# A graph-network kernel: relation rows by 32-row block matmuls in two sets of PSUM banks

### What is the reference?

```python
xn = layernorm(x)                               # no gain, no bias
# relation part: messages per (relation, source), block-diagonal in 8 blocks of 32 channels
agg = segment_sum(xn[src] * edge_weight, edge_type * N + dst)        # reshaped to [8, N, 8, 32]
gnn = einsum('rnbi,rbio->nbo', agg, W.reshape(8, 8, 32, 32))
x = x + gnn + mix(xn)                           # mix: linear attention, layer norm, MLP, layer norm
x = x + experts_top2(layernorm(x))              # 8 experts, hidden size 1024
```

### What was edited?

For a tile the products are now eight matmuls: for each half c of the channels and each block b of 32 channels in it, the 32 rows of block b of the transposed tile against the 32x(8x32) weights of the block, 128x256 out. The four blocks of a half lie on four 32-row strips of TensorE and go to four different banks. There are two sets of four banks, taken in turn by the tiles; the transposes use the first bank of the tile's set. TensorE now issues the matmuls of tile t and then the transposes of tile t + 1. ScalarE copies the transposed tile once, and the matmuls read that copy. Evictions are two of 128x512 on each of ScalarE and VectorE, which put the blocks back in channel order. Normalisation goes tile by tile, five tiles ahead, with the power on GpSimd for each tile; the separate copy of the normalised rows is gone. x is loaded in cuts of 1, 2, 3, 9 and 10 tiles. The relation weights come by ScalarE's queue, and the edge arrays after ScalarE's first copy. Of the other constants all but one are loaded behind the last store, and TensorE and ScalarE wait for all of them before the next stage. The last store has 64 rows.

```diff
 TensorE
-            def turn_next(t, j):
-                pe.wait_ge(xs_ready, t + 1)
-                if not isinstance(t, int) or t >= 2:
-
-                    pe.wait_ge(xT_kept, t - 1 + ONE)
-                    pe.wait_ge(xT_ready, t - 1 + ONE)
+            def turn(t):
+                pe.wait_ge(xn_ready, t + 1)
+                if t >= 2:
+
+                    pe.wait_ge(y0_kept, t - 1)
                 for c in range(CC):
-                    last = pe.transpose(p45[:, bass.ds(t % 2, 1), c * P:(c + 1) * P].rearrange("p o n -> p (o n)"),
-                                        xs[:, j, c * P:(c + 1) * P], ident[:, :])
-                last.then_inc(xs_turned, 1)
-            def message(t, j):
-                pe.wait_ge(xT_ready, t + (1 + ONE))
-                for c, kept, made in ((0, y0_kept, y0_made), (1, y1_kept, y1_made)):
-                    pe.wait_ge(kept, t + ONE)
-                    for b in range(2):
-                        last = pe.matmul(pg[:, 2 * c + b, :], xTs[:, j % LG, c, :],
-                                         wblk[:, c, b * 4:b * 4 + 4, :].rearrange("p r o -> p (r o)"),
-                                         start=True, stop=True)
-                    last.then_inc(made, 1)
+                    last = pe.transpose(yset[t % 2][:, 0, c * P:(c + 1) * P], xn[:, t, c * P:(c + 1) * P], ident[:, :])
+                last.then_inc(xn_turned, 1)
+            def message(t):
+                pe.wait_ge(xT_kept, t + 1)
+                if t >= 2:
+                    pe.wait_ge(y1_kept, t - 1)
+                for c in range(CC):
+                    for b in range(KB):
+                        k = slice(b * HD, (b + 1) * HD)
+                        mm = pe.matmul(yset[t % 2][:, b, c * C:(c + 1) * C], xnT[k, t, c, :], wblk[k, c, :, k],
+                                       start=True, stop=True)
+                        if c == CC - 1 and b % 2:
+                            mm.then_inc((y0_made, y1_made)[b // 2], 1)
+            turn(0)
+            for t in range(NT):
+                message(t)
+                if t + 1 < NT:
+                    turn(t + 1)
...
 ScalarE
+            def turned_kept(t):
+                act.wait_ge(xn_turned, t + 1)
+                act.activation(xnT[:, t].rearrange("p c n -> p (c n)"), yset[t % 2][:, 0, 0:C], ACT.Copy)\
+                   .then_inc(xT_kept, 1)
+            def message(t):
+                j = t % LG
+                act.wait_ge(y0_made, t + 1)
+                if t >= LG:
+                    act.wait_ge(y_stored[j], 16 * (t // LG))
+                y = ys[:, j, :, :].rearrange("p r (c b o) -> p b c r o", c=CC, b=KB)
+                for b in range(2):
+                    kept = act.activation(y[:, b], yset[t % 2][:, b, :].rearrange("p (c r o) -> p c r o", c=CC, r=R), ACT.Copy)
+                kept.then_inc(y0_kept, 1)
+            turned_kept(0)
             act.dma_start(dstrow[:, :], a["dstrow"]).then_inc(edges_loaded, 16)
             for dst, name in ((srcT, "srcT"), (relT, "relT"), (dstT, "dstT"), (ew, "ewT")):
                 act.dma_start(dst[:, :], a[name]).then_inc(edges_loaded, 16)
+            for t in range(NT):
+                if t + 1 < NT:
+                    turned_kept(t + 1)
+                message(t)
+            act.wait_ge(const_loaded, 16 * CONSTS)
...
 SyncE
+            for t in range(NT):
+                j, rows_kept = t % LG, (P if t < NT - 1 else LAST_ROWS)
+                sp.wait_ge(y0_kept, t + 1)
+                sp.wait_ge(y1_kept, t + 1)
+                sp.dma_start(y_v[t * P:t * P + rows_kept], ys[0:rows_kept, j, :, :]).then_inc(y_stored[j], 16)
+            for dst, name in ((wkvT, "wkvT"), (ones, "ones"), (blockmask, "blockmask"), (nodemask, "nodemask"),
+                              (wqT, "wqT"), (vecs, "vecs"), (b1T, "b1T"), (w1T, "w1T"), (w2T, "w2T"),
+                              (wg, "wg"), (bg, "bg"), (eb1T, "eb1T"), (capcol, "capcol"),
+                              (iota8, "iota8"), (padrows, "padrows"), (upper, "upper"), (eb2, "eb2")):
                 sp.dma_start(dst[tuple(slice(None) for _ in a[name].shape)], a[name]).then_inc(const_loaded, 16)
...
 GpSimd
+            def scaled(t):
+                pool.wait_ge(spread0, t + 1)
+                pool.tensor_tensor(var0[:, t:t + 1], mv0[:, t, 1:2], eps[:, :], ALU.add).then_inc(guarded0, 1)
+                pool.wait_ge(guarded0, t + 1)
+                pool.tensor_tensor(rs0[:, t:t + 1], var0[:, t:t + 1], minus_half[:, :], ALU.pow).then_inc(scaled0, 1)
+            for t in range(SCALES_AHEAD):
+                scaled(t)
+            pool.wait_ge(bias_loaded, 16)
+            for t in range(NT):
+                pool.wait_ge(xn_ready, t + 1)
+                pool.tensor_tensor(acc[:, t, :], acc[:, t, :], ln2b[:, :], ALU.add).then_inc(bias_added, 1)
+                if t + SCALES_AHEAD < NT:
+                    scaled(t + SCALES_AHEAD)
...
 VectorE
+            def evict(t):
+                j = t % LG
+                dve.wait_ge(y1_made, t + 1)
+                if t >= LG:
+                    dve.wait_ge(y_stored[j], 16 * (t // LG))
+                y = ys[:, j, :, :].rearrange("p r (c b o) -> p b c r o", c=CC, b=KB)
+                for b in range(2, KB):
+                    kept = dve.tensor_copy(y[:, b], yset[t % 2][:, b, :].rearrange("p (c r o) -> p c r o", c=CC, r=R))
+                kept.then_inc(y1_kept, 1)
+            def early(k):
+                for f, back in ((seen, 0), (spread, 1), (normed, 2)):
+                    if 0 < k - back < NT:
+                        f(k - back)
...
+            for t in range(NT):
+                early(t + AHEAD)
+                evict(t)
+                if t == 2 * LG:
+                    index()
```

More of the change, by code:

```diff
@@ L42 @@
 TOK, WT, EX = C, C + 1, C + 3
-ARENA = 2 * LG * C + LG * C + CC * R * P + LG * R * C
+KB = P // HD
+CONSTS = 17
+LAST_ROWS = 64
+AHEAD = 5
+SCALES_AHEAD = 4
+X_CUTS = (0, 1, 3, 6, 15, 25)
+ARENA = SLOTS * GT * C + 4 * C + CC * (P + 1) + CC * KW + 12 * C + 2 * HEADS + LG * C + 368 + 4 * C + MC * P + 32
 def build(nc, a, out):
+    assert X_CUTS[-1] == NT and (NT - 1) * P + LAST_ROWS >= N
     assert NT == LG * LG and NT % 2 and TAIL == 2 and ROUNDS % 2 == 0
@@ L77, in build @@
         b1T = sb("b1T", [P, CC])
+        wblk = sb("wblk", [P, CC, R, P])
+        ln2b = sb("ln2b", [P, C])
         wqT = sb("wqT", [P, CC, C])
@@ L102, in build @@
         oh = sb("oh", [P, 2, GT, P])
+        st0 = sb("st0", [P, NT, 6])
+        mv0 = sb("mv0", [P, NT, 2])
+        rs0 = sb("rs0", [P, NT])
+        var0 = sb("var0", [P, NT])
+        minus_half = sb("minus_half", [P, 1])
         st = sb("st", [P, LG, 6])
@@ L120, in view @@
             return arena[:, lo:lo + n]
[L122 to L129, removed]
+        ys = view(0, LG * R * C).rearrange("p (j r c) -> p j r c", j=LG, r=R)
+        assert LG * R * C <= ARENA
         ring = view(0, SLOTS * GT * C).rearrange("p (s j c) -> p s j c", s=SLOTS, j=GT)
@@ L187, in build @@
                             flat[:, CC * HID:CC * HID + MC * C].rearrange("p (m f) -> p m f", m=MC)))
[L190 to L194, removed]
+        banks = pb("banks", [P, 8, 512])
+        pg = banks[:, 0:4, :]
+        p45 = banks[:, 4:6, :]
+        p4, p5, p6, p7 = (banks[:, k, :] for k in range(4, 8))
+        yset = [banks[:, 0:4, :], banks[:, 4:8, :]]
         hbank = [pg[:, 0, :], pg[:, 1, :], pg[:, 3, :], p5[:, :]]
-        x_first, x_rest = sem("x_first"), sem("x_rest")
-        msg_w_loaded, vecs_loaded, const_loaded, edges_loaded = (
-            sem("msg_w_loaded"), sem("vecs_loaded"), sem("const_loaded"), sem("edges_loaded"))
+        x_loaded = [sem(f"x_loaded{k}") for k in range(len(X_CUTS) - 1)]
+        msg_w_loaded, bias_loaded, const_loaded, edges_loaded = (
+            sem("msg_w_loaded"), sem("bias_loaded"), sem("const_loaded"), sem("edges_loaded"))
         ranges_stored, ranges_loaded = sem("ranges_stored"), sem("ranges_loaded")
@@ L205, in build @@
                                                             sem("ranges_ready"), sem("zeros_ready"))
-        dve_a = sem("dve_a")
-        xs_ready, xs_turned, xT_kept, xT_ready = sem("xs_ready"), sem("xs_turned"), sem("xT_kept"), sem("xT_ready")
-        xn_kept, bias_added = sem("xn_kept"), sem("bias_added")
+        xn_ready, xn_turned, xT_kept = sem("xn_ready"), sem("xn_turned"), sem("xT_kept")
+        seen0, spread0, guarded0, scaled0 = sem("seen0"), sem("spread0"), sem("guarded0"), sem("scaled0")
+        minus_ready = sem("minus_ready")
+        bias_added = sem("bias_added")
         y0_made, y1_made, y0_kept, y1_kept = sem("y0_made"), sem("y1_made"), sem("y0_kept"), sem("y1_kept")
@@ L291, in _ @@
             x_v = a["x"].rearrange("(t p) c -> p t c", p=P)
[L292 to L301, removed]
-                sp.dma_start(dst[tuple(slice(None) for _ in a[name].shape)], a[name]).then_inc(const_loaded, 16)
@@ L304, in _ @@
[L304 to L313, removed]
```

(125 more changed lines are left out.)

40 lines of the change are left out of this document (6 added, 34 removed).

### What did one profiled run look like?

How to read it: one execution, slowest core, us unless ns; L and a number is a source line. 1 busy time by engine, 2 the same in 40 slices (tenths; PEclk the granted TensorE clock), 3 DMA queues, 4 the chain that set the end, 5 groups by cost and what they waited for, 6 DMA issues and landing times.

```text
span 1126.6 us, 20774 instructions
## 1 busy us (share of the span) xinstructions
PE 956.4 (85%) x4884; PEld 761.0 (68%) x4885; DVE 516.9 (46%) x1777; ACT 358.8 (32%) x806; POOL 547.9 (49%) x562
## 2 busy tenths in 40 slices
PE   6998888887778787888887760999999999999995
PEld 2444455555656565666665650999999999999995
DVE  5743243346665666766777760222222222222221
ACT  3443222222222122212222650334433344333342
POOL 3440777777777777777774376112212222122221
PEclk9999899999898999999999655899999999999998
DMA  9877333333333333333332563123342342422221
GB/s 344 344 265 298 99 105 105 103 107 103 104 106 102 103 104 106 102 102 104 104 104 67 193 223 135 29 44 103 108 112 38 107 112 35 110 38 38 34 37 24
DMA packets 54408, 129.53 MB, mean 115 GB/s; under 512 B 11086, under 2 KB 33998, under 8 KB 48880
## 3 DMA queue, kind: packets, MB, share of 16 engines
q0 software_dynamic: 29200, 65.38, 23.0%
q1 hardware_dynamic: 22192, 46.07, 11.5%
q10 hardware_dynamic: 2992, 17.81, 4.2%
HBM read 84.56 MB, written 44.67 MB: 115 GB/s over the span
## 4 chain that ended last, share of the span: by engine, by line
PE 40%; POOL 34%; issue 17%; DVE 4%; DMA 2%; ACT 1%; ACTq 1%; DVEq 0%; POOLq 0%; SPq 0%
POOL arena L403 32%; PE pg L916 17%; PE pg L909 12%; PE p L909 4%; PE pg L669 3%; PE p L887 1%; POOL acc L363 1%; DVE st L951 1%; PE pg L778 1%; DMA out<-arena,toki 1%; PE pg L858 1%; POOL xn L362 0%; DMA acc<-in_x 0%; ACT arena L579 0%; DMA arena<-rel_messages,idx 0%
## 5 line engine op out<-in xcount | busy, mean ns | idle before, releaser
L403 POOL DMA_INDIRECT arena<-rel_messages,idx x392 | 376.2, 960 | 150.0 <-issue 150.0
L778 PE MATMUL pg<-arena,oh 128*128 128x256 f32 x976 | 257.5, 411 | 91.9 <-DMA arena<-rel_messages,idx 44.5
L778 PEld LDWEIGHTS pg<-arena,oh 128*128 128x128 f32 x976 | 187.4, 201 | 163.6 <-issue 138.6
L430 POOL DMA_INDIRECT out<-arena,toki x55 | 85.5, 1554 | 332.9 <-DVEq L1345 326.6
L632 ACT ACTIVATE arena<-pg,eb1T 128x128 f32<-128x128 f32 x330 | 120.3, 368 | 267.6 <-PE pg L909 231.1
L1058 DVE TENSOR_SCALAR oh<-iota,dstf,ew 128x128 f32 x488 | 141.5, 362 | 97.4 <-PE pg L778 65.3
L916 PE MATMUL pg<-xn,arena 128*128 128x256 f32 x496 | 112.2, 379 | 0.0
L916 PEld LDWEIGHTS pg<-xn,arena 128*128 128x128 f32 x496 | 91.8, 190 | 11.2
L909 PE MATMUL pg<-arena,xn 128*128 128x128 f32 x744 | 96.1, 280 | 2.4 <-ACT arena L632 1.8
L909 PEld LDWEIGHTS pg<-arena,xn 128*128 128x128 f32 x744 | 92.4, 196 | 4.8 <-ACT arena L632 2.4
L669 PE MATMUL pg<-arena 128*128 128x512 f32 x200 | 92.7, 603 | 1.3 <-DVE arena L961 1.2
(11 more groups left out here) (148 smaller groups left out, 1102.6 us busy)
## 6 DMA issues: line engine op xcount, KB each, us to landing
rel_messages<-arena SPq DMA_DIRECT2D x25, 1024.0 KB, 3.9
xn<-in_ew ACTq DMA_DIRECT2D x8, 1024.0 KB, 5.9
xnT<-in_ew ACTq DMA_DIRECT2D x8, 1024.0 KB, 7.1
arena<-expert_rows SPq DMA_DIRECT2D x56, 132.0 KB
arena<-rel_messages,idx POOLq DMA_INDIRECT x392, 2.7
acc<-in_x SPq DMA_DIRECT2D x5, 640.0 KB, 10.6
out<-acc SPq DMA_DIRECT2D x1, 3200.0 KB, 15.3
expert_rows<-padrows SPq DMA_DIRECT2D x8, 132.0 KB, 1.8
```

The costliest lines, as they stand in the source:

```text
L403: pool.indirect_dma_start(out=ring[:, s, j, :], out_offset=None, in_=y_dram[:, :], in_offset=bass.IndirectOffsetOnAxis(ap=idx[:, c:c + 1], ...
L430: pool.indirect_dma_start(out=out[:, :], out_offset=bass.IndirectOffsetOnAxis(ap=toki[:, 0:1], axis=0), in_=yo, in_offset=None, compute_op ...
L778: mm = pe.matmul(pg[:, bass.ds(p % 4, 1), 0:C], oh[:, s % 2, j, :], ring[:, s, j, :], start=(j == 0), stop=(j == GT - 1))
```

### How long did it take before?

| | us |
|---|---|
| median of 3 runs (lowest, highest) | 1127.91 (1127.66, 1129.23) |
| the profiled execution, its own time | 1128.35 |
| its span in the profile | 1126.6 |
| PE (TensorE matmuls) busy over the span | 956.4 |
| POOL (GpSimd) busy over the span | 547.9 |
| first gather issued at | 113.03 |
| granted TensorE clock, mean over the span | 0.936 |

### Faster or slower?

The edit saved 1.5% of the run time.

The kernel takes 1111.12 us (1109.44 to 1112.25) against 1128.22 us for the kernel before: a ratio of 0.9846, 95% interval [0.9829, 0.9863], 17 us less where 25 were predicted. The gain of 1.5% is well clear of the spread of the runs.

What follows compares the result with a forecast made beforehand. TensorE was taken to bound the first stage: first matmul at about 10 us, 25 x 3.0 = 75 us of tiles, a last half store of about 3; gathers 25 us sooner, so 1127.9 - 25 = 1103 us, range 1092 to 1124.

Steps and rivals of the forecast that it cites:

- TensorE bounds the first stage, and the end follows the first gather: First stage up to the first gather at 113.03 us: TensorE-bound; the kernel's end moves with that gather nearly one for one.
- The matmuls of a tile, taken as 1.6 us, between 0.9 of streaming and 2.3 of weight loads: First stage, per tile: four strips streaming together need 0.9 us, 16 weight loads in line 2.3 us; 1.6 us taken.
- the forecast's range: Whole kernel: time predicted at 1103 us, range 1092 to 1124 us.
- Transposes at 0.4 us, copy and hand-offs at 0.8: First stage, per tile: next tile's transposes (0.4 us) and ScalarE's copy with two hand-offs (about 0.8) no longer hidden behind matmuls.
- The sum: First stage: first matmul at about 10 us, 25 x 3.0 = 75 us of tiles, last half store; gathers start near 88 us.
- 3 of a last store: End of the first stage: a last half store of about 3 us instead of 3.88.
- Faster 0.84, the same 0.03: Whole kernel: chances given to the outcome, faster 0.84, same 0.03, slower 0.13.
- Transfers as the next limit, at 2.6 us a tile: First stage: limit just below TensorE's; a store of 1.05 MB at 410 GB/s takes 2.6 us a tile.
- The constants behind the stores cost nothing: Gather stage: TensorE enters some 8 us after the gathers; the ring of six groups should absorb it.
- The way to slower: First stage: strips not streaming together or a falling clock makes a tile about 4.9 us, time 1150 us; slower 0.13.
- The strips not streaming together: First stage, one way to slower: the tile becomes about 3.7 + 0.4 + 0.8 = 4.9 us, the time 1150 us.
- The lower clock: First stage, other way to slower: granted clock falls as TensorE idles in each tile; tile about 4.9 us, time 1150 us.

### Why the prediction held, and which of its steps missed

**Main cause.** The kernel went from 1128.2 to 1111.1 us mainly because a tile of the first stage takes 3.18 us instead of 3.65. The 392 gathers start 14.7 us sooner: 12.8 of it lie in the tiles (25 of 3.65 us against 24 of 3.18 and a last one of 2.16), 2.1 in the first product, which starts at 9.18 us instead of 11.25. The other terms nearly cancel: the tiles were held up for another 4.0 us before (1.3 of it in the first tile, at the lower level of the clock) and for 3.8 after, in a wait for a load, and the last store took 0.5 longer. The gain in the tile needs both halves of the change, the block matmuls and the new order:

| tile, first gather, time (ratio) | full-height matmuls | block matmuls on four strips |
|---|---|---|
| transposes in front | 3.65, 113.0, 1128.2 us (kernel before) | 3.94, 113.0, 1126.8 us (0.997) |
| matmuls in front | 4.39, 126.9, 1139.8 us (1.010) | 3.18, 98.3, 1111.1 us (0.985, the change) |

The upper left cell is the kernel before itself, with one set of banks, banks of their own for the transposes and normalisation in fives; the other three differ from each other in nothing but products, their evictions and order. Full-height matmuls behind the transposes with two bank sets were not run.

The left column ran at TensorE's upper level behind the first tile, the right one at the lower. With two bank sets the transposes go to a bank that ScalarE is still emptying. With the transposes in front TensorE idles 1.26 us a tile for that, while ScalarE's two evictions run (1.09 us); with the matmuls in front the evictions run behind them, and only the copy of 0.39 us lies bare. Full-height matmuls of 3.70 us cannot pay for that copy.

**TensorE bounds the first stage, and the end follows the first gather.** Right. In both kernels and all nine variants of the changed one the gathers took 492.5 to 494.8 us from first to last start, wherever they began. Against the kernel before, the time came out 0.6 to 3.3 us lower than the shift of the first gather alone would put it, in the change and in seven of the variants; the other two compute other rows and had one tile of experts fewer.

**The matmuls of a tile, taken as 1.6 us, between 0.9 of streaming and 2.3 of weight loads.** This is the step that missed. They took 2.09 us. The loads, priced at 146 ns by those of the transposes, are not the reason: with half of them and the same columns it was 2.09 us again, at the clock of this stage. The streaming is, because the clock stood at its lower level for the whole stage. TensorE begins there, and in the changed kernel it did not leave it before the next stage, though it was busy for 17.16 of 20 us; nor did it with the one long wait of the stage removed. With ten full-height matmuls ahead of the first tile the same block matmuls took 1.15 us, 3.2 times less than the 3.70 us of the full-height form. The Trainium skill, page "TensorE: Matmul & The Clock Gate", section "Measured speedup vs the span model", gives a measured speedup of 3.07x for four row strips of 32 and 512 columns; the 3.2x here, with float32 and 256 columns at the upper level of the clock, is close to it.

By themselves the ten matmuls brought the first gather only 1.6 us forward (96.7 us, the kernel 1109.8, ratio 0.984), since the level was lost in the wait for the load of ln2b, the row that GpSimd adds; that load moved forward, by itself, brought 2.7 us. Together they brought 13.5: the level held for 13 tiles, the first gather came at 84.8 us, and the kernel took 1099.7 us (ratio 0.975). This lies in the forecast's range as 1111.1 does.

**Transposes at 0.4 us, copy and hand-offs at 0.8.** Measured 0.63 and 0.45 us, 1.08 for 1.2. The transposes too ran at the lower level; in the kernel with full-height matmuls in the new order, at the upper level, they took 0.23 us on the chain. The steps of a tile were forecast at 2.8 us and rounded up to 3.0 for waits; that margin, for which no wait was named, took up half of the miss against 3.18.

**The sum.** The first gather was forecast at 88 us, from a first matmul at 10, 75 of tiles and 3 of a last store; it came at 98.3. The first matmul was 0.8 us sooner, the tiles cost 3.5 more. The wait for ln2b, a small load queued behind 3.2 MB of x, cost 3.8: with that load moved forward the first gather came at 95.6 us and the kernel took 1108.9 (ratio 0.981). It could have been read in the code, since GpSimd waits for it ahead of the scale of the fifth tile. The last store took 4.40 us for half the rows instead of 3, longer than the 3.88 us of the whole one before; the eviction ahead of it (1.4) and GpSimd's start (1.0) had been left out. So the forecast's range held by its width: 10 us of the 25 were missing at the first gather.

**Faster 0.84, the same 0.03.** The time did fall, but by 1.5% instead of 2.2%. Whoever counts less than 2% as the same finds the outcome in the case that was given 0.03.

**Transfers as the next limit, at 2.6 us a tile.** Right, and hidden until the clock was up: with the ten matmuls and one more full-height matmul in each tile TensorE's part fell to 1.99 us, and the stores held the stage at 418 GB/s and a share of 1.01, at 2.4 to 2.6 us for the last tiles. That kernel took 1100.7 us (ratio 0.975).

**The constants behind the stores cost nothing.** Right, though TensorE entered the gather stage 11.1 us behind the first gather where 8 were said. With the constants loaded ahead of the stores TensorE entered the next stage 16 us sooner, at 93.6 us, and the kernel took 1113.4 us (ratio 0.986, the same within the intervals).

**The way to slower.** The forecast named two ways to a tile of 4.9 us. The strips not streaming together did not come: with all blocks on one strip the matmuls of a tile took 7.19 us instead of 2.09. The lower clock did come, but not by the way that was named, a fall as TensorE idles in each tile: it never rose, and where it had been raised it held through idle times of 0.47 us in each tile. It did not make the kernel slower, because the price was worked out as 3.7 us for the matmuls, and the strips at half speed still need only 2.09. That four strips more than outweigh half the clock was in the forecast's own numbers (0.9 us doubled is 1.8).

### What carries over to other kernels?

Before a stage with new matmul forms is priced, ask what will raise the clock in it, and check the level by a record whose duration is known at both levels, not by the granted clock alone. Ten full-height matmuls in TensorE's idle start, with one wait removed, brought the first gather 13.5 us forward, almost as much as the whole change; either alone brought less than 3. A wait inside the stage can cost the level as well as its own length, so small loads that any engine waits for early go ahead of the bulk. When matmuls get shorter, ask what was hidden behind them: the order of issue decided between 3.94 and 3.18 us a tile.

### What did the runs show of the hardware?

- 32-row float32 matmuls on four strips did not raise TensorE's clock from 1.2 to 2.4 GHz in 80 us at 17.16 us busy of 20, nor did they on one strip in over 200 us; full-height ones raised it within one tile (loads of 0.34 us up to 12.63 us, 0.19 from 13.26 on).
- Once raised, the level lasted through 13 tiles of block matmuls, with 6.05 us busy of 8 in mid-stretch and idle times of up to 0.97 us between them. It was gone behind idle times of 4.19, 2.17 and 1.6 us. What decides between these is open.
- The granted clock of a window reads 1.00 until the trace holds a first change, also where durations show the lower level: 631 ns for 379 on the same matmul.
- A store of 64 rows on 64 partitions (0.5 MB) landed in 4.3 to 5.4 us (9.98 us behind a queue of stores), no sooner than one of 128 rows (1 MB, median 3.9 us before and 4.5 us after the change), also where the stores were 8.28 us apart (4.30 us) and where no constants were loaded behind it (4.49 us). Why is open.
